# One decoder layer on one core: weight halves of two token groups packed into joint chunks, buffer clearing spread out, norm roots moved later

## The chip, the cores and the metric

The kernel runs on one core of one Trainium2 chip. The metric is the device time of one execution in microseconds (us). TensorE (PE in the profile) multiplies, VectorE (DVE) and ScalarE (ACT) do elementwise work and empty the matmul banks, GpSimd (POOL) does elementwise work and issues indirect transfers, SyncE (SP) issues transfers. ScalarE can issue transfers too (ACTq in a row is such an issue).

## The reference, cut to what matters

There are 16 sequences of 256 tokens with 256 columns, in three stages, each followed by a residual and a layer norm:

```python
x = _layernorm(x + _L0_attn_ref(x, ...))           # qkv, rope on q and k, 16 heads of 16 columns, softmax
x = _layernorm(x + _L0_xattn_ref(x, ctx_1024, ...)) # one head of 256 columns, own context
x = _layernorm(x + _L0_ffn_ref(x, ...))
# _L0_ffn_ref, x of shape (4096, 256), SHARED_FF = 704, 16 experts of 128, top 2
shared = silu(x @ shared_w_gate.T) * (x @ shared_w_up.T) @ shared_w_down.T
shared = shared * sigmoid(x @ shared_gate_w.T)
probs = softmax(x @ gate_w.T); rw, sel = top_k(probs, 2); rw = rw / rw.sum()
gu = einsum('nd,edf->nef', x, w_gate_up); g, h = split(gu, 2)
out = einsum('nef,efd,ne->nd', silu(g) * h, w_down, combine) + shared
```

## The kernel before, in words

Every product runs on values split into a high and a low part, three matmuls for each pair of operands (`product`, L111). There are three blocks in order, and each engine has a program written out by hand; semaphores tie them, and a block ends when all engines have ended theirs.

**Self-attention** (`self_attention`) is a pipeline of steps i = -2 to 17. In step i the q, k and v of sequence i+2 are made, the scores by query of sequence i (`ps_s`, whose row maxima VectorE takes), and the scores by key of sequence i-1 (`ps_t`, whose exponentials ScalarE takes, L624) with their product with v (`ps_o`). A step runs over 16 heads n. From step 14 on nothing of a new sequence is made, and step 16 has only the scores by key of sequence 15. The rotary step is `rope` on VectorE (L709, L705, L706); GpSimd adds its two parts (L794) and the roped bias (L798, from `roped_b`, which VectorE makes at the start, up to L724). The q and k parts go out to memory (`parts_out`) and come back as `q_stack` and `k_stack`, one pair per sequence; the maxima go by `m_rows` into `q_stack` (L325). ScalarE also issues 16 transfers of 640 KB that write zeros over `expert_rows` (L617), at the start of steps 14 to 17 (5, 5, 4 and 2 of them), all ahead of that step's first exponential. SyncE waits for all of them at the end of the block. SyncE brings the shared weights in pieces `s_raw` (L393) in steps 2 to 12, and ScalarE splits each at head 8 of the step after. At the end PE runs 10 products into an unread bank (`idle_products`, L118).

**Cross-attention** comes next; the change leaves it alone, and it computes shared chunks 0 and 1 near its end.

**The back end** (`back_end`) works on 8 groups of 512 tokens. The 704 shared columns are padded to 768 and cut into FC = 6 chunks of 128, so there are 48 chunks c. Chunk c is `hidden(c)`, 12 matmuls of 512 columns for gate and up, then silu on ScalarE, the product on VectorE (`gated`), the split (`hi`, `hidden_lo`), and `down(c)`, 12 matmuls of 256 columns (L1720) into `y_at`; PE does hidden(c) and then down(c-1). The first 24 chunks run beside the scatter: once the places of the tokens are known (`placed`), GpSimd issues 64 indirect transfers (L2135) of the rows into `expert_rows`. When these have landed, 79 blocks of 128 rows pass through the experts. The other 24 chunks run beside 64 indirect gathers of the expert outputs (L2146), again issued by GpSimd. VectorE adds the gathered pairs of tiles (`combine`, paced by `combined_at(c)`), adds the shared output of a finished group (`outputs`), and takes mean and variance (`measure`); GpSimd takes the root for each quad of tiles (`root`, L2156 and L2158) in between its gathers, VectorE makes `shift`, ScalarE normalises (L1863), and SyncE writes the tiles out. `root(q)` comes after the gathers of pair m = 2q+4, that is two quads behind.

Of the kernel before, what the change touches and what calls it, by code (L numbers as in the profile page):

```python
# [10 lines left out]
P = 128  # L11
# [161 lines left out]
def self_attention(nc, a, heads_dram, stacks_dram, ident, expert_rows, w_sgu, w_sdn, w_cross, low, bridge):  # L173
# [12 lines left out]
    with ExitStack() as ctx:  # L186
# [94 lines left out]
        def piece_raw(j):  # L281
            raw = s_raw[j % 2][:, 0:columns_of(j)]
            return raw if j < GU_PIECES else raw.rearrange("p (f n) -> p f n", f=2)
# [9 lines left out]
        CLEARED_IN = {NB - 2: (0, 5), NB - 1: (5, 10), NB: (10, 14), NB + 1: (14, NB)}  # L293
# [10 lines left out]
        def _(sp):  # L304
# [60 lines left out]
            def step(i):  # L365
# [24 lines left out]
                if 0 <= j < S_PIECES:  # L390
                    if j >= 2:
                        sp.wait_ge(s_lo, j - 1)
                    sp.dma_start(piece_raw(j), piece_source(j)).then_inc(s_in[j % 2], 16)  # L393
# [187 lines left out]
        def _(act):  # L581
# [22 lines left out]

            def x_parts(b, i):
# [6 lines left out]
            def step(i):  # L612
                p, s, t, x = i + 2, i, i - 1, i - 2
                for piece in range(*CLEARED_IN.get(i.n, (0, 0))):
                    if piece == 0:
                        act.wait_ge(rows_zero, 1)
                    act.dma_start(expert_rows.rearrange("(k p) d -> p k d", p=P)[:, piece * CLEAR:(piece + 1) * CLEAR, :],  # L617
                                  no_rows[:].unsqueeze(1).broadcast_to([P, CLEAR, D])).then_inc(rows_cleared, 16)
                for n in range(H):
                    if t.inside():  # L620
                        act.wait_ge(t_full, H * t.n + n + 1)
                        if n % GH == 0 and H * t.n + n >= RING:
                            act.wait_ge(pv_done, GROUPS * t.n + n // GH - 1)
                        act.activation(probs[:, n % RING], ps_t[n % 2].rearrange("p (t q) -> p t q", t=TT),  # L624
                                       ACT.Exp).then_inc(exp_done, 1)
                    if n == 1 and t.inside():
                        maxima_out(i, "MT1", 1, t)
                    if n == 8 and 0 <= i.n - S_FIRST - 1 < S_PIECES:
                        j = i.n - S_FIRST - 1
                        act.wait_ge(s_in[j % 2], 16 * (j // 2 + 1))  # L630
# [43 lines left out]
            x_parts(Step(0, 0), None)  # L674
            pipe.steps(act, step)

        @block.vector
        def _(dve):
# [7 lines left out]
            for c in range(2):  # L686
                dve.memset(neg_m[c][:], 0.0)
            for p in range(VS):
                last = dve.memset(v_aug[p][:, :, :, HD:32], 0.0)
            last.then_inc(zeroed, 1)  # L690
            dve.wait_ge(zeroed, 1)
            for p in range(VS):
                last = dve.memset(v_aug[p][:, :, :, HD:HD + 1], 1.0)
            last.then_inc(zeroed, 1)

# [24 lines left out]
            for tile in range(TT):  # L720
                times_cos(roped_b[:, tile], qkb_e[:], tile)
                rotate(t2[:, 0], qkb_e[:], tile).then_inc(bias_step, 1)
                dve.wait_ge(bias_step, ready + 2 * tile + 1)
                dve.tensor_tensor(roped_b[:, tile], roped_b[:, tile], t2[:, 0], ALU.add).then_inc(bias_step, 1)  # L724
# [1528 lines left out]
```

## Time and profile before

| | us |
|---|---|
| median of 3 runs (lowest, highest) | 946.05 (940.3, 947.41) |
| profiled execution, own time | 938.34 |
| its span | 936.4 |
| granted TensorE clock, mean | 0.933 of full |
| busy: PE, DVE, ACT, POOL | 815.5, 628.0, 468.3, 405.0 |

The span is cut by the program into self-attention (0 to 371 us), cross-attention (to about 580), shared chunks with the scatter (to 692), experts (to 820) and shared chunks with the gathers (to 923), with a tail to 936.4. A timeline row gives start, duration, engine, line, operation, written and read tensors, a count, and in brackets how long the engine had been idle and what released it. A clock of 1.00 is 2.4 GHz and 0.50 is 1.2 GHz.

### The profile page before, as it was taken

Reading aid. Unit: us, or ns where it says so; the run is one execution under the profiler, and the core shown is the slowest. Engines: PE = TensorE matmul, PEld = TensorE weight load, DVE = VectorE, ACT = ScalarE, POOL = GpSimd, SP = SyncE. Lnnn points to the kernel's source line nnn. Section 1 sums busy time; section 2 is a strip of 40 time slices with the busy share of each in tenths; the row PEclk is TensorE's granted clock in tenths of the full one; section 3 lists DMA queues with packets and bytes.
Section 4 is the critical chain, followed back from the end, with each engine's and each line's share of the span. In section 5 each row is a group of like instructions: output and inputs, shape, how many; then the busy total and the mean of one; then the engine's idle time right before and its main releaser. Section 6 shows DMA issues by size and latency. Waiting matters only on the chain. (4 is left out here: it accounts for less than half of the span.)

```text
span 936.4 us, 19397 instructions
## 1 busy us (share of the span) xinstructions
PE 815.5 (87%) x6018; PEld 663.6 (71%) x6019; DVE 628.0 (67%) x1473; ACT 468.3 (50%) x1104; POOL 405.0 (43%) x424
## 2 busy tenths in 40 slices
PE   3589999999996778799999997899979999999993
PEld 2466666666664444688888984788779899888883
DVE  6367888888886430477777765866547777747886
ACT  1126676776774453365666653244325545523443
POOL 4443444444442001677777740377720000067772
PEclk9678999999999575899999998999989999999997
DMA  3665888888888966466666433358545555434642
GB/s 101 219 180 176 260 256 259 252 262 251 267 251 261 308 204 149 72 141 141 141 145 148 114 113 103 133 176 274 186 141 172 168 157 170 150 94 135 194 135 90
DMA packets 194644, 167.37 MB, mean 179 GB/s; under 512 B 82128, under 2 KB 179024, under 8 KB 190928
## 3 DMA queue, kind: packets, MB, share of 16 engines
q1 hardware_dynamic: 177936, 139.22, 52.1%
q0 software_dynamic: 6144, 16.79, 5.5%
q10 hardware_dynamic: 10496, 10.49, 3.4%
q8 instruction: 39, 0.64, 0.3%
q14 instruction: 29, 0.24, 0.1%
HBM read 86.10 MB, written 75.89 MB: 173 GB/s over the span
## 5 line engine op out<-in xcount | busy, mean ns | idle before, releaser
L758 DVE TENSOR_REDUCE neg_m<-ps_s 128x2 f32<-128x512 f32 x256 | 161.8, 683 | 44.0 <-PE ps_s L456 44.0
L624 ACT ACTIVATE probs<-ps_t 128x512 f32<-128x512 f32 x256 | 144.2, 601 | 73.6 <-PE ps_t L462 54.6
L111 PE MATMUL ps_f<-w_cross,w_sgu 128*128 128x512 f32 x552 | 133.6, 391 | 0.6 <-issue 0.6
L456 PE MATMUL ps_s<-k_stack,q_stack 48*128 48x256 f32 x512 | 109.4, 331 | 26.7 <-ACT probs L624 16.3
L2146 POOL DMA_INDIRECT w_gu<-expert_outputs,pos x64 | 65.0, 1015 | 155.4 <-DMA expert_outputs<-low 136.8
L456 PEld LDWEIGHTS ps_s<-k_stack,q_stack 48*128 48x128 f32 x512 | 76.0, 201 | 75.7 <-issue 59.2
L462 PE MATMUL ps_t<-q_stack,k_stack 49*128 49x256 f32 x512 | 112.2, 340 | 5.7 <-ACT probs L624 5.7
L111 PEld LDWEIGHTS ps_f<-w_cross,w_sgu 128*128 128x128 f32 x552 | 100.8, 188 | 19.9 <-issue 0.7
L111 PE MATMUL ps_g<-w_qkv,x_hl 128*128 128x512 f32 (+1 forms) x384 | 89.0, 380 | 16.7 <-DVE w_qkv L684 11.2
L794 POOL TENSOR_TENSOR w_dn<-w_dn 128x512 f32<-128x512 f32 x32 | 40.8, 1275 | 134.0 <-DVE w_dn L706 134.0
L1720 PEld LDWEIGHTS ps_f<-w_sdn,hid_hl 128*128 128x128 f32 x576 | 74.8, 191 | 15.5 <-DVE hid_hl L2004 4.6
L111 PEld LDWEIGHTS ps_g<-w_qkv,x_hl 128*128 128x128 f32 x384 | 64.6, 209 | 29.1 <-DVE w_qkv L684 10.9
L1720 PE MATMUL ps_f<-w_sdn,hid_hl 128*128 128x256 f32 x576 | 77.0, 283 | 9.1 <-DVE hid_hl L2004 7.6
L462 PEld LDWEIGHTS ps_t<-q_stack,k_stack 49*128 49x128 f32 x512 | 77.2, 205 | 9.7 <-ACT probs L624 6.8
L2135 POOL DMA_INDIRECT expert_rows<-x_all,pos x64 | 67.1, 1049 | 38.0 <-issue 19.2
L111 PE MATMUL ps_f<-w_gu,hid_hl 128*128 x474 | 78.3, 302 | 0.4 <-DVE hid_hl L2035 0.4
L478 PE MATMUL ps_o<-probs,low 128*32 128x256 f32 x1024 | 77.2, 424 | 0.6 <-ACT w_dn L597 0.6
L1814 ACT CAST hid_hl<-low 128x512 fp32r<-128x512 f32 x46 | 28.5, 620 | 74.9 <-DVE low L2000 74.9
L111 PEld LDWEIGHTS ps_f<-w_gu,hid_hl 128*128 128x128 f32 x474 | 63.6, 196 | 1.6 <-issue 0.9
L1402 POOL TENSOR_TENSOR att<-w_dn,rec 128x512 f32<-128x512 f32 x16 | 20.7, 1294 | 80.6 <-DVE rec L1239 80.6
L2000 DVE TENSOR_TENSOR low<-low,ps_f 128x512 f32<-128x512 f32 x46 | 31.5, 685 | 33.3 <-PE ps_f L111 33.3
L1808 ACT ACTIVATE low<-ps_f 128x512 f32<-128x512 f32 x46 | 27.4, 595 | 42.0 <-PE ps_f L111 42.0
(209 smaller groups left out, 1674.1 us busy)
## 6 DMA issues: line engine op xcount, KB each, us to landing
q_stack<-stacks SPq DMA_DIRECT2D x16, 896.0 KB, 5.7
k_stack<-stacks SPq DMA_DIRECT2D x16, 896.0 KB, 8.4
stacks<-q_hl SPq DMA_DIRECT2D x48, 256.0 KB, 2.8
stacks<-k_hl SPq DMA_DIRECT2D x48, 256.0 KB, 3.3
expert_rows<-no_rows ACTq DMA_DIRECT2D x16, 640.0 KB, 6.4
low<-expert_rows SPq DMA_DIRECT2D x79, 128.0 KB, 2.1
expert_outputs<-low SPq DMA_DIRECT2D x79, 128.0 KB, 1.8
x2T_parts<-x_hl SPq DMA_DIRECT2D x32, 256.0 KB, 2.3
```

The costliest lines, as they stand in the source:

```text
L111: last = pe.matmul(out, lhs(l, c), rhs(r, c), start=(n == 0), stop=(n == len(todo) - 1))
L456: by_query = pe.matmul(ps_s[(H * s.n + n) % SCORES][:, k * N:(k + 1) * N], q[q_rows, slab, k * P:(k + 1) * P], kk[q_rows, slab, :], start= ...
L462: by_key = pe.matmul(ps_t[n % 2][:, k * N:(k + 1) * N], kk[k_rows, slab, k * P:(k + 1) * P], q[k_rows, slab, :], start=True, stop=True)
L478: last = pe.matmul(ps_o[32 * j:32 * j + 32, 0:N], v_aug[b.n % VS][:, k, HALF * side + slab, :], probs[:, slot % RING, k, :], start=(k == 0 ...
L624: act.activation(probs[:, n % RING], ps_t[n % 2].rearrange("p (t q) -> p t q", t=TT), ACT.Exp).then_inc(exp_done, 1)
L758: dve.tensor_reduce(neg_m[c][:, :, row], ps_s[(H * s.n + n) % SCORES].rearrange("p (t k) -> p t k", t=TT), AX.X, ALU.max, negate=True).the ...
L794: pool.tensor_tensor(t1[:, tile], t1[:, tile], t2[:, tile], ALU.add).then_inc(rope_b, 1)
L1720: last = pe.matmul(y_at(k.c // FC, q), hid_hl[k.c % 2][:, l, q * P:(q + 1) * P], w_sdn[:, r, f, :], start=(f == 0 and n == 0 and q % 2 == ...
L1814: act.copy(hid_hl[c % 2][:, 0], hid[c % 2][:]).then_inc(hid_hi, 1)
L2000: dve.tensor_tensor(hid[c % 2][:], hid[c % 2][:], ps_up[c % 2][:, :], ALU.mult).then_inc(hid_done, 1)
L2135: pool.indirect_dma_start(out=xs, out_offset=bass.IndirectOffsetOnAxis(ap=pos[:, k, t:t + 1], axis=0), in_=tile(t), in_offset=None).then_i ...
L2146: pool.indirect_dma_start(out=moved[t][:, k, :], out_offset=None, in_=ys, in_offset=bass.IndirectOffsetOnAxis(ap=pos[:, k, t:t + 1], axis= ...
```

## The change

1. **Clearing.** The 16 clearing transfers no longer stand in bundles. Five are issued by ScalarE at the very start, after the first `x_parts`; the other eleven one at a time after heads 1, 5, 9 and 13 of steps 14, 15 and 16.
2. **Start.** On VectorE the bias of tile 0 follows `rope` of tile 0, the bias of tile 1 follows `rope` of tile 1, and the zero and one fills of `neg_m` and `v_aug` come at head 14 of step -2. Before, all of it came ahead of the first rope.
3. **Joint chunks.** Two groups share the chunk with their last 64 columns: 11 chunks for a pair of groups instead of 12, so 44 in all, 22 early and 22 late. In a joint chunk the gate product (of the first group) and the up product (of the second) both use 128 weight columns, 64 of gate and 64 of up. The padding of the weights is filled with the other half's tail for it by 8 more, narrower transfers of `s_raw` pieces. Silu and `gated` become two operations of 64 partitions each, `down` 24 matmuls of 64 rows.
4. **Roots.** `root(q)` comes after the gathers of pair m = 2q+6, three quads behind, with four sets of small buffers instead of two; `combined_at` is `(5 * (c - FIRST_LATE) - 8) // 7` instead of `(2 * (c - FIRST_LATE) - 4) // 3`.
5. **Idle products.** PE runs 36 of them before the experts.

```diff
-        CLEARED_IN = {NB - 2: (0, 5), NB - 1: (5, 10), NB: (10, 14), NB + 1: (14, NB)}
+        CLEARED_FIRST, CLEARED_AT = 5, (1, 5, 9, 13)
...
-                for piece in range(*CLEARED_IN.get(i.n, (0, 0))):
...
+                    if i.n >= NB - 2 and n in CLEARED_AT:
+                        piece = CLEARED_FIRST + len(CLEARED_AT) * (i.n - NB + 2) + CLEARED_AT.index(n)
+                        if piece < NB:
+                            clear(piece)
...
             x_parts(Step(0, 0), None)
+            act.wait_ge(rows_zero, 1)
+            for piece in range(CLEARED_FIRST):
+                clear(piece)
...
                         rope(i, 0, p)
+                        if p.n == 0:
+                            bias(0)
...
                         lo_of(i, "KT", k_hl, k_hi, p)
+                        if p.n == 0:
+                            cleared()
...
+    PAIR, JOINT = 2 * FC - 1, FC - 1
+    CHUNKS = PAIR * GROUPS_ALL // 2
...
+                if c >= 2:
+                    pe.wait_ge(silu_done, c - 1)
+                    if joint(c - 2):
+                        pe.wait_ge(hid_done, c - 1)
...
+                        if joint(c):
+                            ends = pe.matmul(y_at(0, q), hid_hl[c % 2][SIDE:P, l, tokens], w_sdn[SIDE:P, r, f, :],
+                                             start=False, stop=(n == 2 and q % 2 == 1))
+                            last = pe.matmul(y_at(1, q), hid_hl[c % 2][0:SIDE, l, tokens], w_sdn[0:SIDE, r, f, :],
+                                             start=(n == 0 and q % 2 == 0), stop=False)
...
             pe.wait_ge(raw_lo, PIECES)
+            idle_products(pe, ps[0], w_sgu, 36)
...
+                if joint(c):
+                    act.activation(hid[c % 2][SIDE:P], ps_gate[c % 2][0:SIDE, :], ACT.Silu)
+                    act.wait_ge(up_full, c + 1)
+                    act.activation(hid[c % 2][0:SIDE], ps_up[c % 2][SIDE:P, :], ACT.Silu).then_inc(silu_done, 1)
...
             for m in range(PAIRS):
                 gather(m)
-                if m >= 4 and m % 2 == 0:
-                    root(m // 2 - 2)
+                if m >= 2 * ROOTS_LATER and m % 2 == 0:
+                    root(m // 2 - ROOTS_LATER)
```

## Rows read from the trace of the kernel before

**Rows 1.** Windows of attention steps 13 to 16: engines' busy time, clock, DMA share, GB/s

```profile
279.00:296.60 17.60, 16.69 (x170) 11.12 (x168) 14.57 (x26) 12.05 (x26) 5.83 (x5) 1.00 0.76 229
296.60:321.90 25.30, 16.46 (x132) 9.52 (x132) 11.11 (x18) 10.74 (x23) 0.00 (x0) 0.66 1.02 317
321.90:342.60 20.70, 15.40 (x134) 9.30 (x136) 10.30 (x16) 10.62 (x23) 0.00 (x0) 0.67 0.60 190
342.60:363.90 21.30, 15.48 (x98) 8.18 (x98) 0.00 (x0) 10.41 (x22) 0.00 (x0) 0.60 0.78 181
```

**Rows 2.** Timeline of ScalarE, 262 to 392 us: clearing issues and group copies

```profile
296.60 7.22 ACTq L617 DMA_DIRECT2D expert_rows<-no_rows  x5
...
321.90 5.17 ACTq L617 DMA_DIRECT2D expert_rows<-no_rows  x5
...
339.34 0.37 ACT L597 COPY w_dn<-ps_o 128x256 f32<-128x256 f32 x1 [0.43 <-PE ps_o L478]
...
342.58 0.37 ACT L597 COPY w_dn<-ps_o 128x256 f32<-128x256 f32 x1 [0.43 <-PE ps_o L478]
342.58 3.66 ACTq L617 DMA_DIRECT2D expert_rows<-no_rows  x4
```

**Rows 3.** Windows of 4 us in steps 15 and 16, same columns as rows 1

```profile
340.00:344.00 4.00, 2.80 (x30) 1.57 (x30) 2.31 (x4) 2.32 (x5) 0.00 (x0) 1.00 0.12 41
...
352.00:356.00 4.00, 3.43 (x24) 1.64 (x23) 0.00 (x0) 2.00 (x5) 0.00 (x0) 0.50 0.57 129
```

**Rows 4.** DMA issues, 296.6 to 321.9 us: count, size, median us to landing

```profile
k_stack<-stacks SPq DMA_DIRECT2D x1, 896.0 KB, 11.8
```

**Rows 5.** Timelines of SP and of PE at the end of self-attention

```profile
357.82 4.27 SPq L346 DMA_DIRECT2D w_dn<-heads_out  x4
...
366.25 4.54 PE L118 MATMUL ps_s<-w_sgu 128*128 128x512 f32 x10
```

**Rows 6.** Timelines of DVE, POOL and PE at the start

```profile
11.75 2.11 DVE L689 MEMSET low<- 128x512 f32 x4
...
19.75 0.69 DVE L709 TENSOR_TENSOR w_dn<-ps_g,w_dn 128x512 f32<-128x512 f32 x1
...
25.11 1.26 POOL L798 TENSOR_TENSOR w_dn<-w_dn 128x512 f32<-128x512 f32 x1
...
43.99 0.80 PE L456 MATMUL ps_s<-k_stack,q_stack 48*128 48x256 f32 x4 [3.95 <-DMA k_stack<-stacks]
```

**Rows 7.** Tile s_raw: time of its transfers from issue to landing

```profile
DMA to landing us min/median/max: 8.3/9.3/10.1
```

**Rows 8.** Chain that ended last: first scatter issue, and landing of the last

```profile
599.81 1.25 POOL expert_rows L2135
...
685.18 5.12 DMA expert_rows<-x_all,pos
```

**Rows 9.** Timeline of PE, last early chunk and first expert block

```profile
687.01 1.70 PE L1720 MATMUL ps_f<-w_sdn,hid_hl 128*128 128x256 f32 x12 [0.80 <-DVE hid_hl L2004]
692.42 1.33 PE L1768 MATMUL ps_f<-ident,low 128*128 128x128 f32 x4 [3.71 <-DMA low<-expert_rows]
```

**Rows 10.** Timeline of PE in step 13: two score matmuls on different rows

```profile
275.32 0.38 PE L456 MATMUL ps_s<-k_stack,q_stack 48*128 48x256 f32 x1
275.32 0.38 PE L462 MATMUL ps_t<-q_stack,k_stack 49*128 49x256 f32 x1
```

**Rows 11.** Chain that ended last, one late chunk of PE: start, us, line, count

```profile
907.01 2.75 PE ps_f L111 x12
909.76 1.43 PE ps_f L1720 x12
```

**Rows 12.** 820 to 937 us: a group, and POOL's first and last gather

```profile
L2158 POOL TENSOR_TENSOR low<-low 128x4 f32<-128x4 f32 x8 | 8.8, 1095 | 0.7
...
822.97 0.98 POOL L2146 DMA_INDIRECT w_gu<-expert_outputs,pos  x1 [136.82 <-DMA expert_outputs<-low]
...
917.24 0.95 POOL L2146 DMA_INDIRECT w_gu<-expert_outputs,pos  x1 [0.30 <-issue]
```

More of the change, by code:

```diff
@@ L685, in _ @@
                               ALU.subtract).then_inc(weights_lo, 1)
[L686 to L694, printed above, removed]
             def columns(v):
@@ L1463, in back_end @@
     LAST = PAIRS - GT // 2
+    NORMS, ROOTS_LATER = 4, 3
     with ExitStack() as ctx:
@@ new lines, in _, with down @@
+            TERMS = ((0, 0), (1, 0), (0, 1))
+            def down(c):
+                f, m, g = first_part(c), c // PAIR, groups_before(c)
+                if c == 0:
+                    pe.wait_ge(counts_read, 2)
+                if c % PAIR == 0 and m:
+                    pe.wait_ge(y_read, GT * (2 * m - 1))
+                if joint(c) and m:
+                    pe.wait_ge(y_read, GT * 2 * m)
+                pe.wait_ge(hid_lo, c + 1)
+                for q in range(GT):
+                    tokens = slice(q * P, (q + 1) * P)
+                    for n, (l, r) in enumerate(TERMS):
+                        if joint(c):
[3 more added lines that the diff above has]
+                                             start=(n == 0 and q % 2 == 0), stop=False)
+                        else:
+                            last = pe.matmul(y_at(g, q), hid_hl[c % 2][:, l, tokens], w_sdn[:, r, f, :],
+                                             start=(c % PAIR == 0 and n == 0 and q % 2 == 0),
+                                             stop=(c % PAIR == PAIR - 1 and n == 2 and q % 2 == 1))
+                    if joint(c) and q % 2:
+                        ends.then_inc(y_full, 1)
+                    if c % PAIR == PAIR - 1 and q % 2:
@@ L1729, in rank_counts, with chunk @@
                 pe.matmul(ps_total, ones[:], both, start=True, stop=True).then_inc(counted, 1)
-            def chunk(c, turn=0):
-                k = Step(turn, c, 2 * FC)
-                hidden(k)
-                if k.least(1):
-                    down(k - 1)
+            def chunk(c):
+                hidden(c)
+                down(c - 1)
             rank_counts()
             for c in range(shared.EARLY):
-                down(Step(0, c))
-            hidden(Step(0, shared.EARLY))
+                down(c)
+            hidden(shared.EARLY)
             for c in range(shared.EARLY + 1, FIRST_LATE):
                 chunk(c)
-            down(Step(0, FIRST_LATE - 1))
+            down(FIRST_LATE - 1)
             pe.wait_ge(hid_done, FIRST_LATE)
@@ L1796, in _ @@
             pe.wait_ge(ye_done, BLOCKS)
-            hidden(Step(0, FIRST_LATE))
+            hidden(FIRST_LATE)
             for c in range(FIRST_LATE + 1, CHUNKS):
                 chunk(c)
-            down(Step(0, CHUNKS - 1))
+            down(CHUNKS - 1)
         @block.scalar
```

183 lines of the change are left out of this document (106 added, 77 removed).

## Prediction

> **What bounds the kernel now.** I read the slices of the page first (which stretch has a low clock or idle engines), then windows over each suspect stretch, then timelines of its engines. No one engine bounds the span; each stretch has its own limit.
>
> The end of self-attention is the weakest stretch. Step 13 takes 17.6 us with PE busy for 16.7 at full clock; steps 14, 15 and 16 have less work and take 25.3, 20.7 and 21.3 us at clocks of 0.66, 0.67 and 0.60 [rows 1]. ScalarE shows why: it issues clearing transfers for 7.22, 5.17 and 3.66 us and runs no exponential meanwhile [rows 2]. PE idles, its clock falls to 0.50, and what follows runs at half speed.
>
> In the early shared chunks the last row to read is not PE's. GpSimd issues scatters from 599.81 on, the last lands at 690.3 [rows 8], and PE, done at 688.7, waits 3.71 us for the first block [rows 9]. In the late chunks PE runs without a gap, 2.75 + 1.43 = 4.18 us a chunk [rows 11], and GpSimd's gathers end only at 918.2 [rows 12]: two limits close together. The start is a chain of small operations: VectorE fills and bias, first rope at 19.75, GpSimd's last addition ends at 26.37, first scores at 43.99 [rows 6].
>
> **Part 1, clearing: -22 us (bounds -9 and -29).** All is measured from 296.60 to the end of the idle products at 366.25 + 4.54 = 370.8 [rows 2, 5], 74.2 us.
> At full clock a group of four heads takes 342.58 - 339.34 = 3.24 us [rows 2], so 13.0 us for a step. ScalarE is idle for 0.43 us ahead of its copy [rows 2] and busy 10.6 us in step 15 [rows 1], so 2.4 us of the 13.0 are free. A clearing issue cost 7.22/5 = 1.44, 5.17/5 = 1.03 and 3.66/4 = 0.92 us in bundles [rows 2]. Four of 0.92 are 3.7 us against 2.4 free: up to 1.3 us a step are exposed, none if a lone issue is cheaper. I take 13.5 to 14.5 us a step for the engines.
> What is late next in step 14 are the transfers. SyncE issues five tables there ahead of the maxima and of the last stack loads, and those now share the DMA engines with three clears (2.0 MB) ahead of the step's end. The old stretch carried 317 GB/s for 25.3 us, 8.0 MB, five clears of 0.64 MB among them [rows 1]. Without these it is 4.8 MB, with two and a half new ones 6.4 MB, which is 20 us at the same rate; but not all of it is ahead of the stacks. I take 18.5 us for step 14: 13.5 and two waits of about 2.5 us (maxima for head 8, stacks for step 15). If k_stack needs its 11.8 us [rows 4] and SyncE is also late, it is 22.
> Step 15 has almost no other transfers: 14.5 us. Step 16 to the end of the block: 12.5 us for its heads, 2 for the last group, and then either the idle products (4.54 us at half clock [rows 5], 2.3 at full) or SyncE's last issues, 4.27 us for the heads [rows 5] and the last groups: 19 us in all. Sum 18.5 + 14.5 + 19 = 52, so 74.2 - 52 = 22.
> The upper cost: 22 for step 14, step 15 at half speed (20.7 less its issue stall of 5.2, plus 3: 18.5), step 16 as before from its first exponential (370.8 - 346.2 = 24.6): 65, a gain of 9. The lower: 13.5 + 13.5 + 18.5 = 45.5, a gain of 29.
> The clock decides much of this. In step 15 it came back to 1.00, in step 16 it stayed at 0.50 though PE was busy 3.43 of 4 us [rows 3]: a step with scores by key alone does not lift it. Both falls follow on an issue stall, so I take it that without the stall it stays up through step 16. The Trainium skill ("TensorE: Matmul & The Clock Gate", Why this matters for your kernels) states that idle gaps between bursts of matmuls bring the half rate back; by that rule steps without gaps stay at full rate and the gain is nearer 29, and the trace agrees as far as both falls follow gaps.
> The five clears at the start are 3.3 MB, 10 us at 317 GB/s, and must be through before the first stacks go out, some 15 us later: hidden; if not, 1 to 2 us of the next part are lost. ScalarE's issues there (up to 7.2 us) lie in a time in which it waits for PE.
> The 8 more `s_raw` transfers cost SyncE some 0.5 to 1.3 us each, at most two in a step, in its idle time. A piece lands after 9.3 us [rows 7] and is wanted after about 17: hidden.
>
> **Part 2, start: -4 us (bounds -2 and -4.2).** Ahead of the first rope go 2.9 us of fills and 4.2 us of bias, the rope waiting from about 14 instead of 19.75 [rows 6]. GpSimd's last addition now waits for bias(1): 14.0 + 1.35 (rope) + 2.1 (bias) + 1.35 + 2.1 = 20.9, and 1.3 for the addition give 22.2 against 26.37 [rows 6]: 4.2 us. The first scores wait for k_stack [rows 6] and move with it. The fills now end at about 28.6, where the second rope would start at 27.8; GpSimd's queue of four additions takes that up except for some 0.3 us.
>
> **Part 3, early joint chunks and idle products: -1.5 us (bounds -3 and +2).** Two chunks fewer save PE 2 x 4.18 = 8.4 us, less the longer `down` twice, but the experts wait for the scatters, which nothing moves [rows 8, 9]. So the chunks give nothing. PE ends near 682, VectorE's outputs at 684, and 36 products of 2.75/12 = 0.23 us [rows 11] last 8.2 us, to 692.2, where the first block comes at 692.42. They keep the clock up, where the first blocks ran at half: four to five blocks, 1.5 us. If PE ends 2 us later, or the products run at half clock, they are the wait: +2 and more.
>
> **Part 4, late joint chunks and roots: -4 us (bounds -0.5 and -8).** PE: 22 chunks instead of 24 save 8.4 us. A joint `down` has 24 matmuls of 64 rows. Two score matmuls on different rows started together at 275.32 [rows 10]; if the pairs run so, a joint `down` is 1.43 us, if not 2.86. Score pairs came nearer 0.17 than 0.12 us apart, so I take 2.0: 8.4 - 2 x 0.6 = 7.2 us. The Trainium skill ("TensorEngine Tiling (Array Packing)", Theoretical Speedup) gives up to two times for 64 rows; that is the end of 1.43 us, and 1.2 us more.
> The silu, product and split of a joint chunk come 1.3 us later, within a slack of about 1.8. But `outputs` and a `combine` now fall together in chunks 28 and 39, each behind another combine: VectorE has, by its timeline, 1.4 us for the chunk, 2.65 for the combine and 1.65 for the outputs to do in 4.18, and PE waits perhaps 1.3 us each time. That leaves PE 4.6.
> GpSimd: from 822.97 to 918.2 are 95.2 us [rows 12]. In its timeline the six roots among the gathers take 11.0 of them, for a root is 0.24 + 1.1 us [rows 12] and a switch, and two also waited 1.2 us for VectorE. Five roots without waits cost 7 to 8: gathers end 3 to 4 us sooner. The tail after the last `gated` (17.6 us) has the same combine, additions, outputs and last roots; a root late behind the gathers and four norms left over instead of three cost up to 1. The least of the two paths counts: 4.
>
> **Sum.** -22 - 4 - 1.5 - 4 = -31.5. Against the profiled 938.34 us that is 906.8. The median of the runs shown is 0.8% above that execution; scaled, 946.05 x 906.8/938.34 = 914, and I give 913.
>
> **Rivals.**
> A. *The end of self-attention stays starved.* A wait for the maxima or the stacks in step 14 takes the place of the issue stall, the clock falls, and step 16 alone does not lift it [rows 3]. Part 1 gives 9 to 12, all together -20: about 926. For it: 317 GB/s were already used and k_stack took 11.8 us [rows 1, 4]. Against it: the same load and wait pattern stands in step 13 without a gap.
> B. *The late stage gives nothing.* VectorE's crowded chunks or the last root behind the gathers hold the end: 938.3 - 28, about 918 scaled.
> C. *Nothing starves.* Part 1 gives 29, joint downs run in pairs: -40, about 905.
> D. *Slower.* The narrow `s_raw` pieces land too late. ScalarE waits for a piece at head 8, ahead of the next exponential, in five steps; from 17 us on each us of landing costs 5. All gains are used up when a piece needs 17 + 31.5/5 = 23.3 us, and at 26 us it is 45 - 31.5 = 13.5 us slower, about 960. Now it is 10.1 at most [rows 7].
>
> **How the numbers follow.** Forecast 0.55, A 0.20, B 0.11, C 0.12, D 0.02. The forecast's case itself spans about 908 to 920. To hold 8 in 10 the range must reach into A and C and take in the bounds: 899 to 929. A measurement here can tell about 1% from no change. Faster by over 1% holds in all cases but D and the worst of A and B together: 0.96; within 1% 0.02; slower 0.02.
>
> **What the profile after would show.** Clearing issues spread over steps 14 to 16 with ScalarE stalled under 1 us at each; clock near 1.00 through step 16; the block ending about 26 us sooner (with the start). First scores near 40 us. Experts still starting 7 us after the last scatter's issue, with PE's products just ahead. Late chunks of 4.18 us, 22 of them, a joint `down` near 2 us, gathers ending 3 to 4 us sooner relative to their start. The prediction is wrong if the clock is at 0.50 in steps 15 and 16, if the products end after the first block has come, or if PE's late chunks show gaps of more than 3 us.

## The result, and the profile after

| | before | changed |
|---|---|---|
| median (lowest to highest), us | 946.22 (940.3 to 947.41) | 918.22 (917.67 to 922.58) |
| profiled execution, its span | 938.34, 936.4 | 917.67, 915.8 |
| granted TensorE clock, mean | 0.933 | 0.949 |

The ratio of the changed kernel to the kernel before is 0.9733, 95% interval 0.9691 to 0.9774: 28 us by the medians, 20.7 by the two profiled executions. The forecast was 913 (899 to 929), which stands for 906.8 in the profiled execution: 31.5 between the profiled ones. By stages, each from its first instruction to the next one's:

| stage of the profiled executions | before | after | gain | forecast |
|---|---|---|---|---|
| start to the end of step 13 (first scores) | 296.60 (43.99) | 295.06 (42.05) | 1.5 (1.9) | 4 |
| step 14 to the first product of cross-attention | 74.5 | 60.5 | 14.0 | 22 |
| cross-attention, routing, to the first scatter | 228.7 | 229.2 | -0.5 | 0 |
| scatters, to the first expert block | 92.6 | 90.3 | 2.3 | 0 |
| experts, to the first late chunk | 128.0 | 127.2 | 0.8 | 1.5 |
| late chunks and the end | 116.0 | 113.6 | 2.4 | 4 |

Windows of the changed kernel cut at its steps 13 to 16 (length, busy us of PE, PEld, DVE, ACT, POOL with counts, clock, DMA share, GB/s) answer to [rows 1]:

```profile
277.80:295.43 17.63, 16.72 (x172) 11.20 (x168) 14.60 (x27) 12.24 (x26) 5.82 (x5) 1.00 0.74 229
295.43:320.12 24.69, 14.62 (x134) 8.66 (x132) 10.65 (x17) 10.84 (x23) 0.00 (x0) 0.68 1.00 289
320.12:333.06 12.94, 11.59 (x134) 6.98 (x132) 10.30 (x16) 10.36 (x23) 0.00 (x0) 0.95 0.81 252
333.06:347.43 14.37, 11.44 (x116) 6.18 (x115) 0.00 (x0) 10.96 (x23) 0.00 (x0) 1.00 0.65 195
```

Step 15 fell from 20.7 to 12.9 us, and in this execution the heads of step 16 run at the full clock. Step 14, at which half of the clearing was aimed, is as long as before: 24.7 against 25.3 us. ScalarE's timeline shows what took the place of the 7.22 us of issues [rows 2]:

```profile
298.98 0.38 ACTq L625 DMA_DIRECT2D expert_rows<-no_rows  x1
...
310.98 0.60 ACT L642 ACTIVATE probs<-ps_t 128x512 f32<-128x512 f32 x1 [9.06 <-PE ps_t L481]
```

A lone clearing issue costs 0.38 to 0.46 us where one in a bundle cost 0.92 to 1.44 [rows 2], but at head 8 ScalarE waits 9.06 us for scores. SyncE's timeline says why they are not there: the maxima of that step go out behind five tables, and TensorE may not start its second eight heads without them.

```profile
297.31 1.30 SPq L369 DMA_DIRECT2D w_dn<-in_x  x1
...
301.01 1.40 SPq L373 DMA_DIRECT2D w_dn<-in_proj_b  x1
302.46 0.91 SPq L373 DMA_DIRECT2D w_dn<-in_bv  x1
303.42 1.22 SPq L343 DMA_DIRECT2D q_stack<-m_rows  x2
...
305.15 0.43 SPq L404 DMA_DIRECT2D k_stack<-stacks  x1
```

TensorE's clock, in windows of 4 us, went with the gap and came back in step 15; unlike [rows 3] it then stayed up:

```profile
300.00:304.00 4.00, 1.48 (x20) 0.68 (x20) 1.27 (x2) 1.46 (x3) 0.00 (x0) 1.00 1.01 294
304.00:308.00 4.00, 0.00 (x0) 0.00 (x0) 0.00 (x0) 0.00 (x0) 0.00 (x0) 0.53 0.96 225
...
320.00:324.00 4.00, 3.88 (x42) 2.41 (x40) 2.90 (x5) 3.24 (x8) 0.00 (x0) 0.83 0.66 224
340.00:344.00 4.00, 3.07 (x27) 1.76 (x28) 0.00 (x0) 3.34 (x8) 0.00 (x0) 1.00 0.98 269
```

That it stayed is not a property of the kernel. Of the four traces with the same code up to the end of self-attention (the changed kernel, e5, e6 and e7 below), two keep the full clock through step 16 and two lose it there. These are windows of e6 and of e7 in the heads of step 16:

```profile
336.00:340.00 4.00, 3.32 (x24) 2.09 (x24) 0.00 (x0) 2.54 (x5) 0.00 (x0) 0.50 0.91 270
344.00:348.00 4.00, 3.32 (x27) 1.97 (x24) 0.00 (x0) 2.54 (x5) 0.00 (x0) 0.50 0.89 257
```

At the block's end TensorE is through sooner than SyncE in this trace. Timelines of PE and of SP, answering to [rows 5]:

```profile
346.93 2.59 PE L118 MATMUL ps_s<-w_sgu 128*128 128x512 f32 x10
355.51 2.04 PE L118 MATMUL ps_x<-w_sgu 128*128 128x512 f32 x4 [5.99 <-PEq L186]
```

```profile
345.96 4.34 SPq L364 DMA_DIRECT2D w_dn<-heads_out  x4
350.35 4.48 SPq L355 DMA_DIRECT2D heads_out<-w_dn  x6
```

All engines leave the block together, at 355.5. SyncE waited from 341.7 to 345.96 for the last batch's first group to land, and then had ten transfers to issue. SyncE's last issue ends the block in all four traces, in e6 and e7 only 0.1 to 0.3 us behind TensorE's products: from ScalarE's last copy of step 13 to the first product of cross-attention it is 60.5 and 61.6 us (e5) where the clock held in step 16, and 60.9 (e6) and 59.9 (e7) where it fell.

**Start**, timelines of DVE and POOL, answering to [rows 6]. The rope products and the bias products have the same width; the first read PSUM and one SBUF tile, the second two SBUF tiles:

```profile
14.83 0.42 DVE L720 TENSOR_TENSOR w_dn<-ps_g,w_dn 128x256 f32<-128x256 f32 x1
...
16.09 1.52 DVE L720 TENSOR_TENSOR probs<-qkb_e,w_dn 128x256 f32<-128x256 f32 x1
```

```profile
15.66 1.68 POOL L827 TENSOR_TENSOR w_dn<-w_dn 128x512 f32<-128x512 f32 x1 [5.93 <-DVE w_dn L721]
...
23.25 1.26 POOL L831 TENSOR_TENSOR w_dn<-w_dn 128x512 f32<-128x512 f32 x1 [1.49 <-DVE w_dn L741]
```

GpSimd's last addition ends at 24.51, against 26.37 before and 22.2 forecast.

**First expert block**, chain that ended last, then timeline of PE, answering to [rows 8, 9]. The last scatter was seen landed 2.39 us behind its issue, not 5.12; the 36 idle products ended 3.18 us too early and the clock was at half again, with six products taking 1.65 us where they take 0.96 a little later:

```profile
670.48 2.39 DMA expert_rows<-x_all,pos
```

```profile
663.44 8.43 PE L118 MATMUL ps_f<-w_sgu 128*128 128x512 f32 x36 [1.18 <-issue]
675.05 0.94 PE L1833 MATMUL ps_f<-ident,low 128*128 128x128 f32 x4 [3.18 <-DMA low<-expert_rows]
676.50 1.65 PE L111 MATMUL ps_f<-w_gu,hid_hl 128*128 x6 [0.51 <-DVE hid_hl L2109]
...
679.94 0.96 PE L111 MATMUL ps_f<-w_gu,hid_hl 128*128 x6
```

**Late chunks.** A joint `down` runs in pairs, one matmul on rows 0 to 63 and one on rows 64 to 127 (PE's timeline; the 24 of the chunk at 828.75 take 1.7 us, as long as 12 of full height at 900.01 below), and PE now waits for VectorE three times:

```profile
829.10 0.28 PE L1778 MATMUL ps_f<-w_sdn,hid_hl 64*128 64x256 f32 x1
829.10 0.28 PE L1780 MATMUL ps_f<-w_sdn,hid_hl 64*128 64x256 f32 x1
```

```profile
838.82 1.69 PE L1783 MATMUL ps_f<-w_sdn,hid_hl 128*128 128x256 f32 x12 [1.23 <-DVE hid_hl L2078]
886.92 1.69 PE L1783 MATMUL ps_f<-w_sdn,hid_hl 128*128 128x256 f32 x12 [1.45 <-DVE hid_hl L2078]
900.01 1.70 PE L1783 MATMUL ps_f<-w_sdn,hid_hl 128*128 128x256 f32 x12 [3.00 <-DVE hid_hl L2078]
```

GpSimd's gathers go from 804.75 to 896.49, 91.7 us, against 95.2 before [rows 12].

### The profile page after: what moved, and what is told of

Same layout as the page of the kernel before. It is cut to its first block and busy times, and to the rows that moved or that the text cites. A ratio compares the mean times of both kernels' runs of the same rounds, so it can differ in the third digit from the quotient of the medians.

```text
span 915.8 us, 19359 instructions
## 1 busy us (share of the span) xinstructions
PE 794.2 (87%) x6006; PEld 647.2 (71%) x6007; DVE 627.2 (68%) x1469; ACT 466.1 (51%) x1100; POOL 407.2 (44%) x424
## 5 line engine op out<-in xcount | busy, mean ns | idle before, releaser
L475 PE MATMUL ps_s<-k_stack,q_stack 48*128 48x256 f32 x512 | 106.7, 324 | 22.7 <-issue 8.8
L111 PE MATMUL ps_f<-w_cross,w_sgu 128*128 128x512 f32 x504 | 122.4, 392 | 0.6 <-issue 0.6
L481 PE MATMUL ps_t<-q_stack,k_stack 49*128 49x256 f32 x512 | 107.6, 324 | 2.3 <-ACT probs L642 2.3
L111 PEld LDWEIGHTS ps_f<-w_cross,w_sgu 128*128 128x128 f32 x504 | 92.0, 188 | 18.8 <-issue 0.7
L481 PEld LDWEIGHTS ps_t<-q_stack,k_stack 49*128 49x128 f32 x512 | 72.7, 193 | 5.6 <-ACT probs L642 4.8
L1783 PEld LDWEIGHTS ps_f<-w_sdn,hid_hl 128*128 128x128 f32 x480 | 62.1, 191 | 15.7 <-DVE hid_hl L2078 10.1
L1783 PE MATMUL ps_f<-w_sdn,hid_hl 128*128 128x256 f32 x480 | 64.3, 284 | 9.7 <-DVE hid_hl L2078 8.2
L497 PE MATMUL ps_o<-probs,low 128*32 128x256 f32 x1024 | 70.2, 393 | 0.6 <-ACT w_dn L616 0.6
L1913 ACT CAST hid_hl<-ps_f 128x256 fp32r<-128x256 f32 x79 | 29.5, 373 | 45.4 <-PE ps_f L1833 45.1
L1435 POOL TENSOR_TENSOR att<-w_dn,rec 128x512 f32<-128x512 f32 x16 | 20.7, 1296 | 66.6 <-DVE rec L1272 66.5
L2109 DVE TENSOR_TENSOR hid_hl<-ps_f,hid_hl 128x256 fp32r<-128x256 f32 x79 | 33.5, 424 | 23.2 <-ACT hid_hl L1913 23.1
## 6 DMA issues: line engine op xcount, KB each, us to landing
low<-expert_rows SPq DMA_DIRECT2D x79, 128.0 KB, 2.1
expert_outputs<-low SPq DMA_DIRECT2D x79, 128.0 KB, 1.7
```

The lines of the kernel that those rows point to most:

```text
L111: last = pe.matmul(out, lhs(l, c), rhs(r, c), start=(n == 0), stop=(n == len(todo) - 1))
L475: by_query = pe.matmul(ps_s[(H * s.n + n) % SCORES][:, k * N:(k + 1) * N], q[q_rows, slab, k * P:(k + 1) * P], kk[q_rows, slab, :], start= ...
L481: by_key = pe.matmul(ps_t[n % 2][:, k * N:(k + 1) * N], kk[k_rows, slab, k * P:(k + 1) * P], q[k_rows, slab, :], start=True, stop=True)
L497: last = pe.matmul(ps_o[32 * j:32 * j + 32, 0:N], v_aug[b.n % VS][:, k, HALF * side + slab, :], probs[:, slot % RING, k, :], start=(k == 0 ...
L1783: last = pe.matmul(y_at(g, q), hid_hl[c % 2][:, l, tokens], w_sdn[:, r, f, :], start=(c % PAIR == 0 and n == 0 and q % 2 == 0), stop=(c % ...
L1913: act.copy(xeT_hl[k.c % 2][:, 0], ps_xeT[k.c % 2][:, 0:D].rearrange("p (c t) -> p c t", c=KC)).then_inc(xeT_hi, 1)
```

## Experiments

Each is the changed kernel with the edit shown, unless said otherwise. Ratios are to the kernel before, run on the same chip beside them. In executions of identical code up to step 14 (the changed kernel, e5, e6 and e7) that step began at 295.06, 298.24, 290.11 and 299.10 us: spans and medians carry several us of this, so each stage is read from its own start. For self-attention that is the time from ScalarE's last copy of step 13 to the first product of cross-attention: 74.5 us before, 60.5 in the changed kernel.

### e3: the clearing alone

The kernel before with part 1 only: the old loop over `CLEARED_IN` is replaced by five clears at the start and single ones in heads 1, 5, 9 and 13 of steps 14 to 16.

> Before, with part 1 (the clearing) alone. By the traces of before and after, the stretch from the first head of step 14 to the start of cross-attention fell from 74.5 to 60.4 us. If part 1 acts alone: 14 us faster than before, ratio 0.985, and the start no later than before. If the first five clears cost something at the start (VectorE and ScalarE chains), first scores come later than 43.99 us by 1 us or more, and the gain is 11 to 13. Rival: the narrow pieces or the earlier start of steps play a part, and the stretch is longer than 63 us.

928.86 us, ratio 0.9838 (0.9783 to 0.9893), and 60.5 us for the stretch, as in the changed kernel, with the same gap at head 8 (timeline of PE). In step 16 the clock was at half here, and the stretch was no longer for it:

```profile
307.54 0.55 PE L456 MATMUL ps_s<-k_stack,q_stack 48*128 48x256 f32 x1 [9.14 <-issue]
```

Part 1 thus makes the 14 us by itself. Its wait has nothing to do with the other parts.

### e1: the tables one step later

```
-                if s.n == NB - 2:
+                if s.n == NB - 1:
                     cross_tables_in()
```

> After, but the five tables for cross-attention are issued by SyncE in step 15 instead of step 14. In the kernel after, PE waits 9.1 us at head 8 of step 14 for the maxima, whose issue stands behind the tables on SyncE (297.3 to 303.4 us). Theory T (the tables hold up the maxima, on SyncE and in the queue): the gap at head 8 of step 14 falls to under 2 us, the clock stays at 1.00 through step 14, and the kernel is 8 to 12 us faster than after. Rival C (the single clears on the shared DMA engines hold up the maxima): the gap stays at 5 us or more and the gain is under 4 us. Third case: the tables land later and delay the block's end, gain under 4 us though the gap is gone.

918.83 us, ratio 0.9746 (0.9676 to 0.9816); the stretch took 56.9, so 3.6 us came of the 8 to 12, and the medians show no gain (918.83 against 918.22). The gap at head 8 went, and a shorter one stood at the first head of step 15, for maxima that were queued behind the stacks and the heads (timeline of PE). The tables were issued from 306.56 on, just behind these maxima, so they shared the way with them here too:

```profile
314.51 0.55 PE L475 MATMUL ps_s<-k_stack,q_stack 48*128 48x256 f32 x1 [4.69 <-DMA q_stack<-m_rows]
```

### e2: nine clears first, none in step 14

```
-        CLEARED_FIRST, CLEARED_AT = 5, (1, 5, 9, 13)
+        CLEARED_FIRST, CLEARED_AT = 9, (1, 5, 9, 13)
...
-                    if i.n >= NB - 2 and n in CLEARED_AT:
+                    if i.n >= NB - 1 and n in CLEARED_AT:
```

> After, but nine clears at the very start instead of five, and the other seven in steps 15 and 16: none in step 14. Rival C (clears hold up the maxima of step 14): the gap at head 8 of step 14 falls under 3 us and the kernel gains 6 us or more. Theory T (the tables do): a gap of 5 us or more stays, gain 0 to 4 us. Nine clears at the start are 5.9 MB, about 19 us: if they reach into the first stacks, first scores come up to 5 us later than 42.05 us.

919.84 us, ratio 0.9714 (0.9646 to 0.9783); the stretch took 60.2. SyncE issued each table in 0.43 to 0.71 us instead of 0.91 to 1.40, but the maxima still came late, as the theory of the tables has it. The first scores came at 42.71, within the 42.01 to 43.10 of the traces with five clears first and the same start:

```profile
309.90 0.55 PE L475 MATMUL ps_s<-k_stack,q_stack 48*128 48x256 f32 x1 [6.12 <-issue]
```

Neither the tables nor the clears are the cause alone. The clears of step 14 account for 2.5 us of the gap (8.67 us before that matmul in the changed kernel and 8.78 to 9.05 in e5 to e7, 6.12 without them), and e8 below shows what goes when the tables are away too. `k_stack` says the same, from issue to landing (DMA issues, 296.6 to 321.9 us): 11.9 us in the changed kernel, 11.4 in e2, 9.9 in e1 and 8.3 in e8. In e1 both tables and clears still ran beside it, only later, so no run has the clears alone there. The clears go out by ScalarE's queue and the stacks by SyncE's. The Trainium skill ("DMA: Bandwidth & Descriptors", Issuing engines are not separate DMA queues) says that transfers of different issuing engines run on the same 16 DMA engines and interleave; the 11.9, 11.4 and 8.3 us agree.

### e8: both, with the tables behind the last maxima

```
-                if s.n == NB - 2:
-                    cross_tables_in()
...
                 if s.inside():
                     maxima_in(i, "MT0", 0, s)
+                if s.n == NB - 1:
+                    cross_tables_in()
```

and e2's edit.

> The changed kernel with nine clearing transfers at the start and none in step 14, and with the five tables of cross-attention issued behind the last maxima of step 15 instead of at the start of step 14. Moving the tables by one step alone turned a 9.06 us wait of ScalarE into a 4.69 us gap of TensorE; leaving step 14 without clearing transfers alone left a gap of 6.12 us. Theory: the maxima and the stacks come late because of what shares the transfers' way with them, and both the tables and the clears do; with both gone no gap above 2 us stands in steps 14 and 15, the clock stays at 1.00 through step 16, steps 14 and 15 take 13.2 us each, and cross-attention starts 3 to 5 us sooner counted from step 14 (now 60.5 us). Rival 1: the stacks and heads alone are enough to make them late (a gap of 3 us or more stays). Rival 2: the tables come late for cross-attention and its first product waits for them instead, 2 us or more later than now.

914.6 us, ratio 0.9715 (0.9661 to 0.9769). Step 14 took 12.9 us, as all its engines need. The first matmul of step 15 then waited 2.01 us, and the clock (windows of 4 us) went down there and was still at half at the end of the block:

```profile
311.87 0.55 PE L475 MATMUL ps_s<-k_stack,q_stack 48*128 48x256 f32 x1 [2.01 <-DMA q_stack<-m_rows]
```

```profile
308.00:312.00 4.00, 1.99 (x26) 1.07 (x26) 1.67 (x3) 1.67 (x4) 0.00 (x0) 0.91 0.70 224
312.00:316.00 4.00, 4.00 (x30) 2.60 (x34) 2.58 (x4) 2.49 (x5) 0.00 (x0) 0.50 0.49 164
...
352.00:356.00 4.00, 3.98 (x10) 2.67 (x9) 0.00 (x0) 0.03 (x1) 0.00 (x0) 0.54 0.34 82
```

The stretch took 59.3: in this trace nearly all that the shorter wait gave was lost to the clock. It is the slowest of e8's four runs; their mean clocks go from 0.936 in this one to 0.958 in the fastest, of 908.41 us.

### e9: idle products in the gap

```
+                if i.n == NB - 1:
+                    pe.wait_ge(read[BANK["QT"]], use(i, "QT"))
+                    pe.wait_ge(s_hi, 1)
+                    idle_products(pe, ps_g[BANK["QT"]], w_sgu, 9)
                 for n in range(H):
                     scores(s, t, n)
```

(on top of e8)

> The kernel with the tables behind the last maxima and nine clearing transfers at the start, and 9 idle products of TensorE (2.1 us at full clock) ahead of the first scores of step 15, nothing else. Without them a gap of 2.01 us was left there, for the maxima that are queued behind the stacks, and the clock was at 0.50 from then until 356, so that cross-attention started 59.3 us after the first copy of step 14. Theory: the loss of part 1 against the forecast is the clock, and that short gap alone is enough to drop it: with it filled, the clock stays at 1.00 through step 16, steps 15 and 16 take 13 us each, SyncE's issues after the last heads are then the limit, and cross-attention starts 49 to 52 us after that copy, 8 us or more sooner. Rival 1: a step with scores by key alone does not hold the clock (step 16 falls to 0.50 anyway): 54 to 56 us. Rival 2: the nine products push the scores back and nothing is won, 59 us or more.

913.59 us, ratio 0.9692 (0.9658 to 0.9727), and 50.7 us for the stretch, within the theory's 49 to 52. Same windows, and the filler in PE's timeline:

```profile
311.18 2.33 PE L118 MATMUL ps_g<-w_sgu 128*128 128x512 f32 x9
```

```profile
308.00:312.00 4.00, 3.42 (x39) 2.24 (x37) 2.57 (x4) 2.92 (x6) 0.00 (x0) 1.00 0.98 302
312.00:316.00 4.00, 3.79 (x33) 2.54 (x35) 2.02 (x4) 1.98 (x5) 0.00 (x0) 1.00 0.23 76
...
336.00:340.00 4.00, 3.32 (x26) 1.78 (x20) 0.00 (x0) 2.11 (x5) 0.00 (x0) 0.50 0.52 171
```

Between these two traces 2.33 us of products bought 8.6 in the stretch. Of these, 3.0 were left at the end of the span, as step 14 began 1.4 us later in e9 and what follows the stretch took 564.0 us instead of 559.8. The medians differ by 1.0 us, and the intervals of the two ratios overlap, so what the fill is worth on the average run is not shown. Toward the end of step 16 the clock fell again, though PE had waited no longer than 0.68 us at a time there: there rival 1 is partly right. The Trainium skill ("TensorE: Matmul & The Clock Gate", Why this matters for your kernels) puts a fall down to idle gaps between bursts of matmuls. What e8 and e9 show at step 15 agrees; the fall in e9's step 16 comes without such a gap, so it is not all there is.

### e4: both biases ahead of the first rope

The calls `bias(0)` and `bias(1)` move from behind the ropes to ahead of the steps; the fills stay late.

> After, but both biases come ahead of the first rope again (the fills stay late). In after two halves of the bias rotation took 1.52 and 1.48 us where before had 0.42, each while GpSimd was adding. Theory P (VectorE and GpSimd hold each other up on buffer to buffer operations): all four halves take 0.42 us, GpSimd's last addition ends at about 23.3 us instead of 24.51, and first scores come about 1 us sooner than 42.05. Rival (the new place of the scratch in probs, or the clears' transfers, slow the operation): the halves still take about 1.5 us and the last addition ends after 24.5.

917.28 us, ratio 0.9701 (0.9654 to 0.9749). No bias product now lies beside an addition of GpSimd, and all take their short time; the last addition ends at 23.24 instead of 24.51 and the first scores come at 40.84 instead of 42.05. With nine clears first as well (e10 to e12) they came at 41.86 to 42.39 all the same (timeline of DVE, e4):

```profile
15.22 0.42 DVE L720 TENSOR_TENSOR probs<-qkb_e,w_dn 128x256 f32<-128x256 f32 x1
```

Moving the fills alone gives more than fills and biases together: the biases went into the one place where they cost 1.1 us more each. The Trainium skill ("SBUF — State Buffer", Who interferes with whom) has it that a VectorE instruction with two SBUF inputs contends with a GpSimd instruction that reads SBUF, and one with a single SBUF input does not; the 1.52 us against the 0.42 agree, and so do the rope products at 19.19 and 19.52 of the changed kernel, which read PSUM and took 0.41 beside the addition that began at 18.82.

### e5: 50 idle products ahead of the experts

`idle_products(pe, ps[0], w_sgu, 36)` with 50.

> The changed kernel with 50 idle products instead of 36 ahead of the first expert block, nothing else. In the changed kernel the 36 end 3.18 us before the first block's rows are there, and the first block products then take 1.62 to 1.65 us each for six instead of 0.96. Theory: the clock fell in that gap; 14 more products at 8.43/36 = 0.234 us are 3.28 us and close it, so the very first block runs at the full clock and some 0.8 to 1.5 us are gained, while the start of the first block moves by 0.2 us at most. Rival: the clock falls for what comes after (the narrow products of the first blocks), not for the gap; then the products still take 1.6 us and nothing is gained, or 0.1 to 0.5 us lost where the rows come sooner than the products end.

920.55 us, ratio 0.9779 (0.9731 to 0.9827). In its stage it does what the theory says: the first block starts 4.59 us behind the last scatter's issue (4.57 in the changed kernel), and at once at the full clock; the late chunks start 126.0 us after it, not 127.2.

```profile
681.93 0.90 PE L1833 MATMUL ps_f<-ident,low 128*128 128x128 f32 x4
683.38 0.97 PE L111 MATMUL ps_f<-w_gu,hid_hl 128*128 x6 [0.55 <-DVE hid_hl L2109]
```

Its median is above the changed kernel's all the same; 1.2 us can't be seen in medians whose runs spread over 8 us.

### e6: combines apart from the outputs; e7: roots two quads behind

```
-            return max(0, min((5 * (c - FIRST_LATE) - 8) // 7, GT * groups_before(c) // 2, PAIRS))
+            return sum(at <= c - FIRST_LATE for at in (3, 4, 5, 7, 8, 9, 10, 12, 13, 15, 16, 18, 19, 21))
```

> The changed kernel with the combines of the late chunks put out of the chunks in which a group's outputs are taken (a list of chunk numbers instead of the quotient), nothing else. Theory: VectorE's crowding at the two group ends is what opens TensorE's gaps of 1.23 us (838.82) and 1.45 us (886.92); they go, the last down product of the late chunks comes about 2.5 us sooner counted from the first late chunk (97.8 us in the changed kernel), and the end follows by 1 to 2.5 us. Rival: VectorE's total work or GpSimd's gathers hold this stage; a gap only moves to other chunks or to the tail, and the time from the first late chunk to the end stays at 113.6 us within 0.7.

916.9 us, ratio 0.975 (0.9709 to 0.9791). PE's gaps of 1.23 and 1.45 us are gone and the one before the last chunk is 2.15 instead of 3.00, yet the last `down` ends 98.7 us after the first late chunk instead of 99.5, and the span ends after 112.8 instead of 113.6: 0.8 us, nearer to the rival.

```
-    NORMS, ROOTS_LATER = 4, 3
+    NORMS, ROOTS_LATER = 4, 2
```

> The changed kernel with the norms' roots two quads behind the gathers instead of three, nothing else; four sets of norm buffers stay. Theory of the prediction: distance is what took the roots' waits out of the gathers. With two, one or two roots wait about 1.2 us for VectorE again, the last gather is issued 1 to 2.5 us later counted from the first, and the end moves by up to that. Rival: in the changed kernel the gathers are not what ends last (VectorE is); the end stays within 0.7 us, whatever the gathers do.

921.18 us, ratio 0.9792 (0.9751 to 0.9832). Three roots wait for VectorE (0.31, 0.70 and 1.99 us) and the gathers last 95.4 us instead of 91.7. The end is 113.4 us after the first late chunk, 0.2 sooner than with three quads. The distance does what it is meant to, and nothing at the end depends on it: past the last chunk it is VectorE that runs almost without a pause, up to 909.7 (timeline of DVE, changed kernel):

```profile
899.88 1.67 DVE L2140 SCALAR_TENSOR_TENSOR x_all<-w_gu,w_top,x_all 128x256 f32<-128x256 f32 x4
...
902.76 3.25 DVE L2140 SCALAR_TENSOR_TENSOR x_all<-w_gu,w_top,x_all 128x256 f32<-128x256 f32 x8
905.93 1.65 DVE L2059 SCALAR_TENSOR_TENSOR x_all<-ps_f,low,x_all 128x256 f32<-128x256 f32 x4
```

### e10: what gained, together

Edits of e4, e5, e6 and e9.

> All that gained by its own stage, together: biases ahead of the first rope, nine clears first and none in step 14, tables behind the last maxima, 9 idle products ahead of step 15, 50 instead of 36 ahead of the first block, combines apart from the outputs. Read from the stages of the single runs: start 1.2 us, first blocks 1.2, late stage 0.8, and 7 to 9 us in self-attention if the theory of the run with idle products in step 15 holds; together 10 to 12 us under the changed kernel, about 905 to 908 us. Rival: the stages hold each other up (scatters or a landing set the next start whatever comes sooner): the sum is under 5 us, 913 us or more.

906.54 us, ratio 0.961 (0.9569 to 0.9652), below the interval of the changed kernel (0.9691 to 0.9774), and in the range of 905 to 908 that the stages gave. In the trace, where the span is 8.9 us shorter than the changed kernel's, the stretch (9.4), the first blocks (1.2) and the late stage (0.8) gained as expected; of the start's 1.2 us the first scores show 0.2, and cross-attention up to the first scatter took 2.9 us longer. The stretch took 51.1 us, with the clock at 1.00 until PE was done; then SyncE kept the block open for 6.34 us and cross-attention started at half speed:

```profile
336.88 2.56 PE L118 MATMUL ps_s<-w_sgu 128*128 128x512 f32 x10
345.78 2.05 PE L118 MATMUL ps_x<-w_sgu 128*128 128x512 f32 x4 [6.34 <-PEq L186]
```

```profile
329.39 2.48 SPq L355 DMA_DIRECT2D heads_out<-w_dn  x2
336.09 4.33 SPq L364 DMA_DIRECT2D w_dn<-heads_out  x4
340.46 4.63 SPq L355 DMA_DIRECT2D heads_out<-w_dn  x6
```

### e11 and e12: at the end of self-attention

e11 is e10 with 36 instead of 10 idle products there. e12 is e10 with 25, and with the transfers of groups 1 and 2 ahead of the loads of the first heads (the wait for `o_last` in cross-attention is left out here):

```
-                                 ).then_inc(o_out[b % 2], 16)
+                                 ).then_inc(bridge.o_last if g else o_out[b % 2], 16)
...
-                        if g == 0:
+                        if g == GROUPS - 2:
                             first_heads_in()
```

> The combined kernel with 36 instead of 10 idle products at the end of self-attention, nothing else. In the combined kernel TensorE is through 6.34 us before SyncE has issued the last transfers, and the clock falls to 0.50 for the start of cross-attention (first four products 2.05 us, eight products of the output projection near 2 us). Theory: 26 more products at 0.23 us are 6.0 us and keep the clock; the start of cross-attention does not move, and the first 12 us behind it become 1 to 3 us shorter. Rival: products there delay the start or the stage is held by VectorE and GpSimd anyway; under 0.5 us.

> The combined kernel with 25 idle products at the end of self-attention and with the transfers of the last batch's groups 1 and 2 issued ahead of the loads of the first heads instead of behind them (they get a semaphore of their own, so that the loads still wait for group 0 alone). Now SyncE waits 4.2 us for group 0 to land and then issues 4.33 + 4.63 us. Theory: SyncE's queue is what ends the block, four of the six issues go into the wait for the landing, and cross-attention starts 1.5 to 2.5 us sooner counted from the last copy of ScalarE, with the clock at 1.00. Rival: the landing of group 0 or of the heads becomes later because the other groups share the DMA engines with it, and the start moves by less than 0.5 us.

911.69 us, ratio 0.9672 (0.9645 to 0.97), and 908.37, ratio 0.9634 (0.9603 to 0.9666): neither beats e10, and both intervals overlap e10's. In both profiled executions the clock fell in step 16, so PE came late to its idle products, and these, not SyncE, ended the block: in e11 SyncE was through at 340.7 and the products at 347.4, and the stretch took 56.4 us; in e12 it took 53.8.

```profile
337.82 9.55 PE L118 MATMUL ps_s<-w_sgu 128*128 128x512 f32 x36
347.68 1.17 PE L118 MATMUL ps_x<-w_sgu 128*128 128x512 f32 x4 [0.30 <-PEq L186]
```

The other half of e11's theory held: from the first product to the first one on `x_hl` cross-attention took 11.5 us instead of 14.0. The changed kernel, which also began at half clock, took 11.8, so the loss is not the same in every execution. In e12 the loads of the heads went out only at 338.32, for group 2, which they now stand behind, was itself late at half clock. Whether the new order pays with the clock kept up stays open.

## Why the prediction came out as it did

The time lies in the range, 5 us above the forecast, and part of this closeness is luck. The sum stands for 906.8 us in the profiled execution, and that took 917.67, 10.9 more. The forecast was then scaled by the 0.8% that the median before lay above its profiled execution; the changed kernel's median lies 0.06% above its own. Every part gained; parts 1, 2 and 4 gained less than their terms, and of part 3 the larger gain was in no term.

- **Part 1, 14.0 instead of 22 us: the step that failed is step 14's 18.5 us.** It was 24.7. The forecast named the wait for the maxima at head 8 and put it at 2.5 us; it was 9.06, and the clock, at half for most of the eight heads behind it, cost 3 more (24.7 less the 12.9 that e8 has for this step and some 8.7 of gap). The old step was taken as transfers at 317 GB/s that shrink with their bytes; what counted was the order. The maxima stood behind 6.0 us of table issues in SyncE's queue, and e2 and e8, beside the changed kernel, show that tables and clears together held up the landings. This is rival A's mechanism in one of its two places. The other, step 16 at half speed, came or stayed away with the execution (it came in e3, e4, e6 and e7), so the forecast's clock near 1.00 through step 16 is half right; it cost nothing in the stretch, since SyncE ends the block. Step 15 was better than forecast (12.9 against 14.5).
- **Part 1, the end of the block: 22.4 instead of 19 us.** SyncE's issues after the landing of group 0 (4.34 + 4.48 us) were put down as 4.27 and the last groups beside PE's work. They end the block in the traces at either clock (60.5 and 61.6 us against 60.9 and 59.9).
- **Lone clearing issues** were bounded at up to 1.3 us exposed a step. They cost 0.38 to 0.46 us and nothing was exposed; of the 13.5 to 14.5 us taken for a step's engines 12.9 were needed. The narrow `s_raw` transfers landed after 9.9 us at most, against 10.1 [rows 7]: rival D had nothing.
- **Part 2, 1.9 instead of 4 us.** The chain of five terms was right but for the bias, 2.1 us in the sum. One half of its rotation took 1.52 and 1.48 us beside GpSimd's additions, and those 1.68 and 1.72 instead of 1.3. e4 takes the overlap away and gets 1.2 us of it back.
- **Part 3, 0.8 instead of 1.5 us.** The 8.2 us of products took 8.43. But counted from the first scatter PE came to them 5.5 us sooner than in the sum (78.7 instead of 84.2; the last `down` came 11.4 us sooner than before, where the sum has under 7) and the rows 2.3 sooner, which leaves the gap of 3.18; the first blocks paid for it. e5 shows the rest of the term, 1.2 us. The 2.3 us of the scatters were in no term. From the last scatter's issue to the first block it is 7.24 us in the kernel before and 7.36 in e3, which has the old chunks, but 4.57 in the changed kernel and 4.6 in e5. So part 1 does not make it. The likely cause is the joint early chunks, whose last `down` now ends 8 us before that issue instead of 3.5 us behind it [rows 8, 9]; no run has them alone, and by which way a chunk would hold up the landing was not tried.
- **Part 4, 2.4 instead of 4 us.** The joint `down` was better than the 2.0 us taken (1.7 in a timeline row, as long as a full one, which the chain counts as 1.43). VectorE's two crowded chunks cost 1.23 and 1.45 us against 1.3 each: right. The gathers ended 3.5 us sooner, as forecast, but the least of two paths was the wrong pair: e7 delays the gathers by 3.7 us and the end stays, e6 takes the crowding away and 0.8 us come. VectorE's own work behind the last chunk, with the 3.00 us by which the last `down` waits for it, is the third path as the timeline shows it; no run takes work off it.
- **Rival B** gives 918, the number measured, and is wrong all the same: it gets there with a full gain in part 1 and none at the end.

## What to carry to other kernels

When an issue stall in an engine's queue is taken away, look in the other queues for what it had hidden: read, for the step that it sat in, what each wait ahead of the next work is queued behind, in issues as in landings, before counting bytes. A short gap of TensorE is to be priced with the clock behind it, not by its length: in one pair of traces a 2 us gap went with 8.6 us in its stretch. Then ask what ends the stretch: where another engine's queue does, as SyncE's here, the half clock may cost nothing. And read the clock in several executions of the same code before taking it for a property of the kernel. Filler products pay where they end just before the awaited transfer, and cost where they become the last to arrive.

## What the hardware showed that was not expected

- A gap of 2.01 us ahead of step 15 was followed by the half clock for some 40 us; with 2.33 us of products in its place, the clock held for 24 us more (e8, e9, one trace each; in e10 to e12, with the same products, it held through step 15 too).
- The clock also fell in step 16 with no wait above 0.68 us, and this differs between executions of the same instructions up to there: it held in the changed kernel and e5 and fell in e6 and e7; it held in e10 and fell in e11, whose code differs only behind step 16.
- Two matmuls of 64 rows on the two halves of the array started within 0.01 us of each other, 24 in the time of 12.
- A two-SBUF-input VectorE product of 128x256 took 1.52 us beside a GpSimd addition and 0.42 without it.
- SyncE's issue of one table took 0.43 to 0.71 us without clears in the step (e2) and 0.91 to 1.40 with them (the changed kernel); but in e8, among the clears of step 15, four of five took 0.44 to 0.48 and one 1.43, so the clears are not the whole reason.
